# The first attention of a two-layer tower: layer-norm root as one GpSimd power, features of two token tiles turned in one run, tokens from one product of 512 columns

## Chip, cores and metric

One core of a Trainium2 chip runs the whole program in one launch. The metric is the device time of the execution in microseconds (us). The time before is the median of three runs.

## The reference, cut to what matters

64 batches of 256 integer tokens are turned into 56 features each (sines, cosines, a logarithm), multiplied by a weight to 256 channels, and passed through two layers. Only the first step and the first attention are touched by the change:

```python
raw = feats.reshape(*values.shape, 7 * K)                # 56 features of a token
h = (einsum('bsf,df->bsd', raw, W) + b) * mask           # mask: token > 0

xn = _layernorm(h)                                       # (x - m) / sqrt(v + 1e-5)
q = k = v = xn.reshape(B, S, 16, 16).transpose(0, 2, 1, 3)
w = where(causal, q @ k.T / sqrt(16), min)
h = h + softmax(w) @ v
... = _layernorm(h)                                      # input of the quantised FFN
```

The rest (a quantised gated FFN, a top-64 sparse attention, a gated FFN with token shift) is not touched.

## The kernel before

The program is a row of phases with a barrier between them: setup, first attention (`attn0_phase`), three phases of the FFN, its last product with the projections, the top-k, and the second attention. Each engine has its own hand-written program in each phase; semaphores order them. The order of work on an engine is thus exactly the order in its code.

**Setup** computes the features of all tokens and writes them to DRAM. One batch is two tiles (`KT` = 2) of 128 tokens; a row of the DRAM array holds a token of each tile, 64 columns per tile, of which 57 carry something (56 features and the mask, which multiplies the bias row of `tok_wT`). The other seven are zero. `G.tok_wT` is the weight, 57 rows by 256 columns.

**The first attention** runs over the 64 batches, two per trip of a hardware loop; the first three or four batches and the last few are written out. Each engine's `body(at)` works on several batches at once:

- TensorE: `scores(at, g)` for four groups of four heads (L624, and the causal mask added at L628), `turned` (L613: the next queries and keys turned to put channels on partitions), `values` (L643), `tokens(at+2)` (L602: the product that makes the tokens two batches ahead), `back` (L652: half of the attention's output turned back to tokens on partitions), `x2_turned` (L662: normalised result turned), and last `feats_turned(at+3)` (L596: the features of a batch three ahead turned, as two transposes).
- ScalarE: the exponentials (L741), and copies out of PSUM (`qk` L733, `oT` L747, `featT` L714, `h0` L721, `xT` L752), and `high` (L727), the f16 rounding of the normalised tokens `xv`.
- VectorE: `norm0(at+1)` (L494 into `a_xv`), `added(at-1, 1)` (L818, L819, L824: the second half of the heads divided by its sums and added to h1), `parts(at+1)` (L809 to L811, which the turn L613 of the next batch waits for), moments of h0 of batch at+2 and of h1 of batch at-1 (L461, L464), the roots of both in one chain (`norm.roots`), `norm1(at-1)` (L494 into `a_x`), `added(at, 0)`, and a maximum (L837).
- GpSimd: a copy of h0 to h1 (L576), which waits for the store of h1 two batches back. SyncE: loads of features (L540), stores of h1 (L544) and of the turned result (L546).

`norm.roots` adds EPS to the variance (L469) and calls `newton_rsqrt`: a shift, a subtraction from a constant (L435, L436) and three rounds of three instructions (L443 to L445), each waiting for the one before. It works on 128x4: two tiles of h0 and two of h1. The other phases already use one `ALU.pow` on GpSimd for their norms, on 128x2 (L1467, L1958).

Of the kernel before, what the change touches and what calls it, by code (L numbers as in the profile page):

```python
# [165 lines left out]
def flat(ap):  # L166
    return ap.rearrange("p a b -> p (a b)")
# [14 lines left out]
def setup_phase(nc, sem, G, ids, consts, w_tok, b_tok, ffn_w, l1_w, mu_r, mu_k, w_score):  # L182

    with ExitStack() as own:
        def tmp(name, shape, dt=F32):
# [24 lines left out]
            sem("feats_ready"), sem("feats_out"))  # L210

# [30 lines left out]
        with nc.Block() as block:  # L242
            @block.sync
            def _(sp):
# [12 lines left out]

                sp.wait_ge(feats_ready, 1)
# [3 lines left out]
                sp.wait_ge(bias_in, 16)  # L262

            @block.gpsimd
            def _(pool):
# [13 lines left out]
                g.memset(feats[:], 0.0).then_inc(feats_zero, 1)  # L279

# [219 lines left out]
def attn0_phase(nc, sem, G):  # L500
    with ExitStack() as own:
        def tmp(name, shape, dt=F32):
# [3 lines left out]
        featT = tmp("featT", [RAW + 1, KT, P])  # L506
# [11 lines left out]
        norm = Norm(tmp, 2)  # L518
        largest = tmp("largest", [P, NB])
# [11 lines left out]
            "xT_out0", "xT_out1", "dve_step", "dve_waited", "pe_waited", "pool_waited", "h1_begun", "init", "x2_seen", "amax_ready")}  # L531
        G4, PR = 4, 8

        with nc.Block() as block:
# [27 lines left out]
            @block.gpsimd  # L562
            def _(pool):
                g = nc.gpsimd
                g.memset(xv[:].rearrange("p s k h d -> p (s k h) d")[:, :, HD:32], 0.0).then_inc(S["init"], 1)
                pool.wait_ge(S["init"], 1)
                g.memset(xv[:].rearrange("p s k h d -> p (s k h) d")[:, :, HD:HD + 1], 1.0).then_inc(S["init"], 1)

                def body(at):

                    wait(pool, S["h0_ready"], at.count(1, 1))
                    wait(pool, S["x2_ready"], at.count(1, -1))
                    wait(pool, S[f"h1_out{at.slot}"], at.half(16))

                    pool.sem_inc(S["pool_waited"], 1)
                    g.tensor_copy(h1[:, at.slot], h0[:, at.slot]).then_inc(S["h1_begun"], 1)  # L576

                over_batches(pool, body, 3, 1)
# [3 lines left out]
                pool.wait_ge(S["init"], 3)  # L582

            @block.tensor
            def _(pe):
                mm, turn = nc.tensor.matmul, nc.tensor.transpose

                def feats_turned(at):
# [6 lines left out]
                    for kt in range(KT):  # L595
                        ins = turn(psB[0:RAW + 1, kt, 0:P], feat[:, at.slot, kt * 64:kt * 64 + RAW + 1], G.ident[:])  # L596
                    ins.then_inc(S["featT_turned"], 1)

                def tokens(at):
                    wait(pe, S["featT_ready"], at.count(1, 1))  # L600
                    for kt in range(KT):
                        ins = mm(psB[:, kt, :], featT[:, kt, :], G.tok_wT[:], start=True, stop=True)  # L602
                    ins.then_inc(S["h0_summed"], 1)
# [103 lines left out]
            def _(act):  # L707
                a = nc.scalar

                def feats_copied(at):  # L710
# [3 lines left out]
                    a.copy(featT[:], psB[0:RAW + 1, :, 0:P]).then_inc(S["featT_ready"], 1)  # L714
# [78 lines left out]
            def _(dve):  # L793
# [18 lines left out]

                def added(at, half):
# [26 lines left out]
                def body(at):  # L840
# [5 lines left out]
                    if has_next:  # L846
                        norm0(nxt)
# [19 lines left out]
                dve.wait_ge(S["init"], 2)  # L867
                for n in range(2):
                    dve.wait_ge(S["h0_ready"], n + 1)
                    norm.moments(steps, v, 1, h0[:, n])  # L870
                    norm.roots(steps, v, 1, 2)
                    if n == 0:
                        norm0(At(0))
                        parts(At(0))
# [1205 lines left out]
def tower(nc, x, tok_consts, tok_w, tok_b, w_gate, w_up, w_down, wq, wk, wv, wo, w_score, w_r, w_k, w_v, mu_r, mu_k, out):  # L2080
    with ExitStack() as ctx:
# [15 lines left out]
        G.tok_wT = sb("tok_wT", [RAW + 1, D])  # L2097
        G.l1_wT = [sb(f"{n}T", [P, DH, D]) for n in ("wq", "wk", "wv", "wo", "w_r", "w_k", "w_v")]
# [63 lines left out]
```

## Time and profile before

| | |
|---|---|
| median of three runs | 3623.25 us (3622.71 to 3626.46) |
| the profiled execution | 3626.54 us |
| its span, first to last instruction | 3624.8 us |
| granted TensorE clock, mean | 0.958 |
| first attention, from its first transpose to its last reduction | 103.7 to 915.5 us |
| busy share of the whole span | TensorE 87%, VectorE 78%, ScalarE 59%, GpSimd 14% |

The shares are means over stages with different limits; for a change in the first attention its own stretch is to be read. In the rows, PE is TensorE, ACT ScalarE, DVE VectorE, POOL GpSimd, SP SyncE, and L with a number is the line of the kernel. Tiles of this phase begin with `a_`; numbers in names are left out, so `a_h` stands for h0 and h1, and `a_x` for x2.

### The profile page before, as it was taken

The numbers are of one execution on the slowest core, as the hardware profiler recorded it, in microseconds if no ns is written. First come the engines' busy times: TensorE is split into PE (matmuls) and PEld (weight loads), VectorE is DVE, ScalarE is ACT, GpSimd is POOL, SyncE is SP. The second block draws the span as 40 slices with busy tenths as digits, with TensorE's granted clock in tenths as the row PEclk, the third lists the DMA queues.
The fourth block names the chain that finished last, engine by engine and source line by source line (L and its number), as shares of the span: only waits on it lengthen the run. The fifth ranks groups of instructions, "written<-read, shape, count | busy, mean of one in ns | idle before, by whom it ended". The sixth has DMA issues, their size and how long they took to land. (4 is left out here: it accounts for less than half of the span.)

```text
span 3624.8 us, 104271 instructions
## 1 busy us (share of the span) xinstructions
PE 3151.9 (87%) x38291; PEld 2517.5 (69%) x38291; DVE 2823.3 (78%) x5429; ACT 2132.1 (59%) x3298; POOL 514.3 (14%) x346
## 2 busy tenths in 40 slices
PE   1799999999899788788879999994599999999998
PEld 1455655665788677577668888884477777777776
DVE  8577777777666899888868888887777777777775
ACT  1688888888455677688844444452244444444444
POOL 1000000000000577500001111110011111111111
PEclk6799999999999999999989999997699999999999
DMA  1211111111577788788867767762223323333331
GB/s 57 64 47 46 51 47 46 50 48 47 214 257 256 271 320 321 271 324 321 322 224 245 243 241 246 245 238 108 76 99 107 107 89 107 94 102 107 95 101 57
DMA packets 191592, 571.60 MB, mean 158 GB/s; under 512 B 21793, under 2 KB 60066, under 8 KB 191394
## 3 DMA queue, kind: packets, MB, share of 16 engines
q1 hardware_dynamic: 191394, 568.55, 44.8%
q8 instruction: 174, 2.85, 0.3%
q14 instruction: 24, 0.20, 0.0%
HBM read 278.01 MB, written 290.46 MB: 157 GB/s over the span
## 5 line engine op out<-in xcount | busy, mean ns | idle before, releaser
L741 ACT ACTIVATE a_e<-a0ps_scores 128x768 f32<-128x768 f32 x512 | 386.8, 807 | 63.6 <-PE a0ps_scores L628 59.3
L896 PE MATMUL pps_ps<-p_xhl,w_upT_hi 128*128 128x256 f16 x1536 | 257.9, 274 | 64.0 <-DVE p_xhl L911 63.8
L2002 DVE RECIPROCAL b_rec<-bps_sums 128x512 f32<-128x512 f32 x64 | 214.9, 3358 | 126.4 <-issue 117.8
L896 PE MATMUL sps_ps<-s_xhl,w_upT_hi 128*128 128x256 f16 x1536 | 257.9, 274 | 58.6 <-DVE s_xhl L911 58.6
L1348 PE MATMUL dps_down<-w_downT_hi,d_ohl 128*128 128x256 f16 x1536 | 275.8, 275 | 15.1 <-DVE d_ohl L1492 15.1
L896 PE MATMUL gps<-g_xhl,w_gateT_hi 128*128 128x256 f16 x1536 | 254.7, 274 | 13.4 <-DVE g_xhl L911 13.4
L1136 POOL TENSOR_TENSOR s_gs<-s_gi,s_sq 128x1536 int32<-128x1536 int32 x64 | 221.3, 3457 | 103.8 <-DVE s_sq L1115 103.8
L643 PE MATMUL a0ps_values<-a_e,a_xv 128*32 128x256 f32 (+1 forms) x4096 | 220.4, 333 | 0.2 <-ACT a_e L741 0.2
L896 PEld LDWEIGHTS pps_ps<-p_xhl,w_upT_hi 128*128 128x128 f16 x1536 | 146.1, 98 | 98.2 <-ACT p_ui L1209 49.1
L1348 PE MATMUL dps_down<-w_downT_lo,d_ohl 128*128 128x256 f16 x768 | 211.1, 275 | 0.0
L896 PEld LDWEIGHTS sps_ps<-s_xhl,w_upT_hi 128*128 128x128 f16 x1536 | 148.2, 98 | 90.4 <-issue 59.7
L896 PE MATMUL sps_ps<-s_xhl,w_upT_lo 128*128 128x256 f16 x768 | 210.6, 274 | 0.0
L896 PE MATMUL pps_ps<-p_xhl,w_upT_lo 128*128 128x256 f16 x768 | 210.5, 274 | 0.0
L896 PE MATMUL gps<-g_xhl,w_gateT_lo 128*128 128x256 f16 x768 | 209.9, 273 | 0.0
L975 ACT COPY g_gate<-gps 128x512 f32<-128x512 f32 x192 | 112.5, 586 | 118.2 <-PE gps L896 118.2
L1888 ACT COPY b_mxT<-bps_sums 128x128 f32<-128x128 f32 x64 | 17.0, 266 | 275.7 <-PE bps_sums L1762 275.7
L1958 POOL TENSOR_TENSOR b_y<-b_var,b_power 128x2 f32<-128x2 f32 x64 | 60.8, 949 | 832.3 <-DVE b_var L2016 832.3
L1348 PEld LDWEIGHTS dps_down<-w_downT_hi,d_ohl 128*128 128x128 f16 x1536 | 151.6, 99 | 34.1 <-DVE d_ohl L1492 15.3
L896 PEld LDWEIGHTS gps<-g_xhl,w_gateT_hi 128*128 128x128 f16 x1536 | 148.2, 98 | 39.0 <-issue 12.6
L1424 ACT CAST d_kv<-dps_kv 128x1024 bf16<-128x1024 f32 x64 | 64.8, 1012 | 183.6 <-PE dps_kv L1373 183.6
L1467 POOL TENSOR_TENSOR d_y<-d_var,d_power 128x2 f32<-128x2 f32 x64 | 91.5, 1430 | 541.1 <-DVE d_var L1503 541.1
L999 DVE TENSOR_REDUCE g_amax<-g_gate 128x1 f32<-128x1536 f32 x64 | 112.2, 1753 | 67.8 <-ACT g_gate L975 67.8
(270 smaller groups left out, 8560.7 us busy)
## 6 DMA issues: line engine op xcount, KB each, us to landing
gate_dram<-g_gate SPq DMA_DIRECT2D x64, 768.0 KB, 3.6
s_gate<-gate_dram SPq DMA_DIRECT2D x64, 768.0 KB, 4.9
gated_dram<-s_gs SPq DMA_DIRECT2D x64, 768.0 KB, 3.6
p_gs<-gated_dram SPq DMA_DIRECT2D x64, 768.0 KB, 5.0
prod_dram<-p_prod SPq DMA_DIRECT2D x64, 768.0 KB, 3.7
d_prod<-prod_dram SPq DMA_DIRECT2D x64, 768.0 KB, 5.8
kv_dram<-d_kv SPq DMA_DIRECT2D x64, 768.0 KB, 3.6
b_kv<-kv_dram SPq DMA_DIRECT2D x64, 768.0 KB, 5.5
```

The source lines that it names most:

```text
L643: ins = mm(out, xv[:, at.slot, part, 4 * g + h, :], ee[:, 256 * part:256 + P * part], start=part == 0 and g % 2 == 0, stop=True, skip_grou ...
L741: a.activation(e[:, n % 4], psS[:, 2 * pr:2 * pr + 2, 0:384], ACT.Exp, scale=ATT_SCALE).then_inc(S["exp_ready"], 1)
L896: ins = mm(out[:, t], w[:, dh, t * P:(t + 1) * P], x[:, dh, :], start=n == 0, stop=n == 3 * DH - 1)
L975: a.copy(gate[:, at.slot, b * 512:(b + 1) * 512], ps[:, 4 * at.slot + b].rearrange("p t q -> p (t q)")).then_inc(S["gate_ready"], 1)
L999: steps.after(v.tensor_reduce(amax[:, 1:2], gate[:, at.slot], AX.X, ALU.max, apply_absolute_value=True))
L1136: nc.gpsimd.tensor_tensor(gs[:, u], gi[:, u], sq[:, u], ALU.mult).then_inc(S["gs_ready"], 1)
L1348: ins = mm(psD[:, u, kt, :], ohl[:, u, part, t, cols], w[:, t, :], start=n == 0, stop=n == 3 * FT - 1)
L1424: a.copy(kv[:, u, :, 0, :], psKV[:]).then_inc(S["part0_ready"], 1)
L1467: g.tensor_tensor(norm.y[:], norm.var[:], power[:], ALU.pow).then_inc(S["root_ready"], 1)
L1888: a.copy(mxT[:], psD[:, 0:P]).then_inc(S["mxT_ready"], 1)
L1958: g.tensor_tensor(norm.y[:, 0:KT], norm.var[:, 0:KT], power[:], ALU.pow).then_inc(S["root_ready"], 1)
L2002: steps.after(v.reciprocal(rec[:], psD[:]))
```

## The change

1. `norm.roots` is no longer called in this phase. VectorE writes the variance (`variances`), GpSimd raises it to -0.5 (`roots`), and VectorE waits for `root_ready` ahead of `norm1(at-1)` and of `norm0(at+1)`. `norm1(at-1)` is moved behind `added(at, 0)`.
2. `feats_turned` turns both tiles of a batch in one transpose of 128 columns; tile 0 then stands on partitions 0 to 56 of `featT`, tile 1 on 64 to 120.
3. `tokens` is one product with `G.tok_both`, 128 rows by 512 columns: a copy of `tok_wT` for each tile on its own rows and columns, and zeros elsewhere. It is made in the setup by a memset and two DMAs.

```diff
@@ setup, SyncE @@
+                sp.wait_ge(bias_in, 16)
+                sp.wait_ge(act_ev, 1)
+                sp.wait_ge(both_zero, 1)
+                for kt in range(KT):
+                    sp.dma_start(G.tok_both[64 * kt:64 * kt + RAW + 1, kt], G.tok_wT[:]).then_inc(both_in, 16)
+
                 sp.wait_ge(feats_ready, 1)
...
@@ setup, GpSimd @@
                 g.memset(feats[:], 0.0).then_inc(feats_zero, 1)
+                g.memset(G.tok_both[:], 0.0).then_inc(both_zero, 1)
...
@@ first attention, GpSimd @@
-                def body(at):
+                def h1_copied(at):
...
+                def roots(n, i0, i1):
+
+                    wait(pool, S["var_ready"], n)
+                    c = slice(i0 * KT, i1 * KT)
+                    g.tensor_tensor(norm.y[:, c], norm.var[:, c], power[:, c], ALU.pow).then_inc(S["root_ready"], 1)
+
+                def body(at):
+                    has_this = at.j is not None or at.off < NB
+                    has_second = at.j is not None or at.off + 2 < NB
+                    has_last = at.j is not None or at.off > 0
+                    if has_this:
+                        h1_copied(at)
+                    roots(at.count(1, 3), 0 if has_last else 1, 2 if has_second else 1)
...
@@ first attention, TensorE @@
-                    for kt in range(KT):
-                        ins = turn(psB[0:RAW + 1, kt, 0:P], feat[:, at.slot, kt * 64:kt * 64 + RAW + 1], G.ident[:])
-                    ins.then_inc(S["featT_turned"], 1)
+                    turn(psB[:, 0, 0:P], feat[:, at.slot, :], G.ident[:]).then_inc(S["featT_turned"], 1)
...
-                    for kt in range(KT):
-                        ins = mm(psB[:, kt, :], featT[:, kt, :], G.tok_wT[:], start=True, stop=True)
-                    ins.then_inc(S["h0_summed"], 1)
+                    mm(flat(psB[:]), featT[:], flat(G.tok_both[:]), start=True, stop=True).then_inc(S["h0_summed"], 1)
...
@@ first attention, ScalarE @@
-                    a.copy(featT[:], psB[0:RAW + 1, :, 0:P]).then_inc(S["featT_ready"], 1)
+                    a.copy(featT[:], psB[:, 0, 0:P]).then_inc(S["featT_ready"], 1)
...
@@ first attention, VectorE @@
+                def variances(i0, i1):
+
+                    c = slice(i0 * KT, i1 * KT)
+                    v.tensor_scalar(norm.var[:, c], norm.aggr[:, c, 1], EPS, None, ALU.add).then_inc(S["var_ready"], 1)
+
...
                     if has_next:
+                        wait(dve, S["root_ready"], at.count(1, 2))
                         norm0(nxt)
...
-                    if has_last or has_second:
-                        norm.roots(steps, v, 0 if has_last else 1, 2 if has_second else 1)
-                    if has_last:
-                        norm1(last)
+                    variances(0 if has_last else 1, 2 if has_second else 1)
                     if has_this:
                         added(this, 0)
                     if has_last:
+                        wait(dve, S["root_ready"], at.count(1, 3))
+                        norm1(last)
                         x2_largest(last)
```

On VectorE, from the variance of one batch to the maximum behind it, before (`a_t` and `a_y` are the Newton steps, `a_rec`, `a_an`, `a_h` the half addition; the nine rows of the three rounds are cut to the first three):

```order
L469 TENSOR_SCALAR a_var<-a_aggr 128x4
L435 TENSOR_SCALAR a_t<-a_var 128x4
L436 TENSOR_SCALAR a_y<-a_t 128x4
L443 TENSOR_TENSOR a_t<-a_y 128x4
L444 SCALAR_TENSOR_TENSOR a_t<-a_t,a_var 128x4
L445 SCALAR_TENSOR_TENSOR a_y<-a_t,a_y 128x4
...
L494 TENSOR_SCALAR a_x<-a_h,a_aggr,a_y 128x256 x2
L818 RECIPROCAL a_rec<-a0ps_back 128x16
L819 TENSOR_TENSOR a_an<-a0ps_back,a_rec 128x256
L824 TENSOR_TENSOR a_h<-a_an,a_h 128x2x128
L837 TENSOR_REDUCE a_largest<-a_x 128x1
```

The same place of the changed kernel, whose lines have moved down (L841 is the variance, L848 to L854 the half addition, L502 the norm):

```order
L841 TENSOR_SCALAR a_var<-a_aggr 128x4
L848 RECIPROCAL a_rec<-a0ps_back 128x16
L849 TENSOR_TENSOR a_an<-a0ps_back,a_rec 128x256
L854 TENSOR_TENSOR a_h<-a_an,a_h 128x2x128
L502 TENSOR_SCALAR a_x<-a_h,a_aggr,a_y 128x256 x2
L867 TENSOR_REDUCE a_largest<-a_x 128x1
L502 TENSOR_SCALAR a_xv<-a_h,a_aggr,a_y 128x16x16 x2
```

The eleven steps are gone, and the half addition stands between the variance and the norm that needs its root.

On TensorE, from the end of one batch into the next, before (a row is one instruction of the code, and each f32 product is two passes in the trace, each transpose one):

```order
L652 MATMUL a0ps_back<-ident,a_oT 128x128 x4
L643 MATMUL a0ps_values<-a_e,a_xv 32x256 x4
L643 MATMUL a0ps_values<-a_e,a_xv 32x128 x4
L596 MATMUL a0ps_misc<-ident,a_feat 57x128 x2
L624 MATMUL a0ps_scores<-a_qk 128x256 x8
```

And in the changed kernel, where L677, L668, L624 and L649 are the same four places:

```order
L677 MATMUL a0ps_back<-ident,a_oT 128x128 x4
L668 MATMUL a0ps_values<-a_e,a_xv 32x256 x4
L668 MATMUL a0ps_values<-a_e,a_xv 32x128 x4
L624 MATMUL a0ps_misc<-ident,a_feat 128x128
L649 MATMUL a0ps_scores<-a_qk 128x256 x8
```

One transpose stands where two stood; nothing has changed its place. The token product, between L613 and L652, goes from `x2` of 128x256 to one of 128x512 in the same way.

## Rows read from the trace of the kernel before

**Rows 1.** Windows of three stretches: start:end, length, busy us (count) by engine, clock, DMA.

```profile
100.00:130.00 30.00, 19.62 (x158) 11.60 (x158) 13.03 (x58) 13.39 (x22) 2.38 (x4) 0.53 0.06 16
500.00:850.00 350.00, 318.66 (x5051) 209.99 (x5048) 265.62 (x967) 309.16 (x510) 20.11 (x29) 1.00 0.13 49
```

**Rows 2.** The longest wait of VectorE, 160 to 850 us: total us, times, longest.

```profile
DVE a_rec L818 <- PE a0ps_back L652: 101.4, 56, 2.2
```

**Rows 3.** Timeline of TensorE, a round and more: start, us, what, idle before, releaser.

```profile
603.22 0.51 PE L624 MATMUL a0ps_scores<-a_qk 32*128 32x256 f16 x16 [0.46 <-ACT a_e L741]
...
604.43 1.13 PE L602 MATMUL a0ps_misc<-tok_wT,a_featT 57*128 57x256 f32 x4
605.49 0.66 PE L652 MATMUL a0ps_back<-ident,a_oT 128*128 128x128 f32 x4
...
608.62 0.39 PE L613 MATMUL a0ps_turned<-ident,a_hl 128*128 128x128 f16 x4 [0.70 <-DVE a_hl L811]
...
611.43 0.61 PE L652 MATMUL a0ps_back<-ident,a_oT 128*128 128x128 f32 x4
611.97 0.86 PE L643 MATMUL a0ps_values<-a_e,a_xv 128*32 128x256 f32 x16
612.76 0.43 PE L596 MATMUL a0ps_misc<-ident,a_feat 128*57 128x128 f32 x2
613.12 0.51 PE L624 MATMUL a0ps_scores<-a_qk 32*128 32x256 f16 x16
...
615.55 0.51 PE L624 MATMUL a0ps_scores<-a_qk 32*128 32x256 f16 x16 [0.37 <-ACT a_e L741]
...
619.19 0.51 PE L624 MATMUL a0ps_scores<-a_qk 32*128 32x256 f16 x16
```

**Rows 4.** Timeline of ScalarE in the same stretch and the next batch.

```profile
611.19 1.51 ACT L741 ACTIVATE a_e<-a0ps_scores 128x768 f32<-128x768 f32 x2 [0.18 <-PE a0ps_scores L628]
...
613.99 1.51 ACT L741 ACTIVATE a_e<-a0ps_scores 128x768 f32<-128x768 f32 x2 [0.40 <-PE a0ps_scores L628]
...
616.94 0.62 ACT L727 CAST a_hl<-a_xv 128x512 f16<-128x512 f32 x1 [0.47 <-DVE a_xv L494]
```

**Rows 5.** Timelines of VectorE and, last row, of GpSimd there.

```profile
606.18 0.26 DVE L818 RECIPROCAL a_rec<-a0ps_back 128x16 f32<-128x16 f32 x1 [1.95 <-PE a0ps_back L652]
...
610.78 0.17 DVE L469 TENSOR_SCALAR a_var<-a_aggr 128x4 f32<-128x4 f32 x1
...
613.17 0.74 DVE L494 TENSOR_SCALAR a_x<-a_h,a_aggr,a_y 128x256 f32<-128x256 f32 x2
...
614.56 0.85 DVE L824 TENSOR_TENSOR a_h<-a_an,a_h 128x256 f32<-128x256 f32 x1
...
616.17 0.73 DVE L494 TENSOR_SCALAR a_xv<-a_h,a_aggr,a_y 128x256 f32<-128x256 f32 x2
...
614.52 0.62 POOL L576 COPY a_h<-a_h 128x512 f32<-128x512 f32 x1 [11.30 <-DMA h_dram<-a_h]
```

**Rows 6.** The two powers on GpSimd, by tile: duration min/median/max in ns.

```profile
L1958 POOL TENSOR_TENSOR b_y<-b_var,b_power x64: 691/963/968, 2599.5 to 3597.1; 128x2 f32<-128x2 f32 x64
...
L1467 POOL TENSOR_TENSOR d_y<-d_var,d_power x64: 692/1407/1514, 1862.8 to 2477.8; 128x2 f32<-128x2 f32 x64
```

**Rows 7.** TensorE in another stage: f32 passes, four to a row.

```profile
2105.32 1.03 PE L1373 MATMUL dps_kv<-wkT,d_xT 128*128 128x256 f32 x4
2106.19 1.03 PE L1373 MATMUL dps_kv<-wvT,d_xT 128*128 128x256 f32 x4
```

**Rows 8.** SyncE's queue in the setup: the last DMA it issues there.

```profile
87.30 0.39 SPq L259 DMA_DIRECT2D feats_dram<-feats  x1
```

**Rows 9.** Start of the attention, ScalarE: the third feature copy.

```profile
112.16 0.37 ACT L714 COPY a_featT<-a0ps_misc 57x256 f32<-57x256 f32 x1 [0.78 <-PE a0ps_misc L596]
```

**Rows 10.** End of the attention, VectorE: the last variance and the last norm.

```profile
910.91 0.17 DVE L469 TENSOR_SCALAR a_var<-a_aggr 128x2 f32<-128x2 f32 x1
...
913.29 0.73 DVE L494 TENSOR_SCALAR a_x<-a_h,a_aggr,a_y 128x256 f32<-128x256 f32 x2
```

More of the change, by code:

```diff
@@ L210, in setup_phase @@
             sem("feats_ready"), sem("feats_out"))
+        both_zero, both_in = sem("both_zero"), sem("both_in")
         NM = NCONST + 1
@@ L261, in _ @@
                 sp.wait_ge(feats_out, 16)
-                sp.wait_ge(bias_in, 16)
+                sp.wait_ge(both_in, 16 * KT)
             @block.gpsimd
@@ L505, in attn0_phase @@
         feat = tmp("feat", [P, 2, KT * 64])
-        featT = tmp("featT", [RAW + 1, KT, P])
+        featT = tmp("featT", [P, P])
         h0 = tmp("h0", [P, 2, KT, D])
@@ L518, in attn0_phase @@
         norm = Norm(tmp, 2)
+        power = tmp("power", [P, 2 * KT])
         largest = tmp("largest", [P, NB])
@@ L530, in attn0_phase @@
             "back_turned", "back_used", "h1_ready", "x2_ready", "xT_turned", "xT_ready", "h1_out0", "h1_out1",
-            "xT_out0", "xT_out1", "dve_step", "dve_waited", "pe_waited", "pool_waited", "h1_begun", "init", "x2_seen", "amax_ready")}
+            "xT_out0", "xT_out1", "dve_step", "dve_waited", "pe_waited", "pool_waited", "h1_begun", "init", "x2_seen", "amax_ready",
+            "var_ready", "root_ready")}
         G4, PR = 4, 8
@@ L566, in _ @@
                 pool.wait_ge(S["init"], 1)
+                g.memset(power[:], -0.5).then_inc(S["init"], 1)
+                pool.wait_ge(S["init"], 2)
                 g.memset(xv[:].rearrange("p s k h d -> p (s k h) d")[:, :, HD:HD + 1], 1.0).then_inc(S["init"], 1)
-                def body(at):
+                def h1_copied(at):
                     wait(pool, S["h0_ready"], at.count(1, 1))
@@ L576, in body @@
                     g.tensor_copy(h1[:, at.slot], h0[:, at.slot]).then_inc(S["h1_begun"], 1)
-                over_batches(pool, body, 3, 1)
+                def roots(n, i0, i1):
[9 more added lines that the diff above has]
+                    roots(at.count(1, 3), 0 if has_last else 1, 2 if has_second else 1)
+                roots(1, 1, 2)
+                roots(2, 1, 2)
+                over_batches(pool, body, 3, 2)
+                body(At(NB))
                 pool.wait_ge(S["amax_ready"], 1)
                 g.partition_all_reduce(G.scale[:, 0:1], amax[:, 0:1], P, RMAX).then_inc(S["init"], 1)
-                pool.wait_ge(S["init"], 3)
+                pool.wait_ge(S["init"], 4)
             @block.tensor
@@ L864, in body @@
                     if has_last:
+                        wait(dve, S["root_ready"], at.count(1, 3))
+                        norm1(last)
                         x2_largest(last)
-                dve.wait_ge(S["init"], 2)
+                dve.wait_ge(S["init"], 3)
                 for n in range(2):
@@ L870, in _ @@
                     norm.moments(steps, v, 1, h0[:, n])
-                    norm.roots(steps, v, 1, 2)
+                    variances(1, 2)
                     if n == 0:
+                        dve.wait_ge(S["root_ready"], 1)
                         norm0(At(0))
@@ L2097, in tower @@
         G.tok_wT = sb("tok_wT", [RAW + 1, D])
+        G.tok_both = sb("tok_both", [P, KT, D])
         G.l1_wT = [sb(f"{n}T", [P, DH, D]) for n in ("wq", "wk", "wv", "wo", "w_r", "w_k", "w_v")]
```

## The prediction

> **What bounds the kernel now.** I read the busy shares of the stretches first. The first attention runs from about 104 to 915 us; in its steady part TensorE, ScalarE and VectorE are busy 91, 88 and 76 per cent at full granted clock [rows 1], so none is full and a loop through several engines must set the pace. The waits of 160 to 850 us name its joint: over 56 batches VectorE waits 1.81 us each for L652 [rows 2]. The timeline of one batch then gives the loop [rows 3 to 5], which the reader can walk:
> - TensorE starts the second scores of a batch at 603.22, runs without a pause through the token product L602 (604.43) to the turn back L652 (605.49), whose last record ends at 606.15.
> - VectorE has been idle 1.95 us for it, starts L818 at 606.18, and goes on through L824 and the copies to L811.
> - TensorE has been idle 0.70 us for L811, starts L613 at 608.62 and runs without a pause through the turn of the features L596 (612.76) to the first scores of the next batch (613.12).
> - ScalarE, idle 0.40, starts the exponentials at 613.99 and ends them at 615.50; TensorE starts the second scores at 615.55, after 0.37 of idleness.
>
> One round is 615.55 - 603.22 = 12.33 us. The Newton steps are not in it: VectorE does them between 610.95 and 613.17, and then still waits the 1.95 us for L652 before it is needed.
>
> **The root.** Removed: eleven VectorE steps behind the variance, which is written at 610.95 while the norm starts at 613.17, so 2.2 us a batch, 0.20 a step. Added: a GpSimd power. No row has it on four columns; on two it took 0.69 to 1.51 us, median 0.96 in one stage and 1.41 in another [rows 6]. Lower bound 0.69; if the arithmetic were all of it, four columns cost twice the worst, 3.0. I take 1.0. In the steady part its cover is complete: the variance is out at 610.95, and the new order has VectorE do the half addition (L818, L819, L824) before the norm, which needs the back turn that starts at 611.43. So 612.1 to about 613.3 for the addition, then norm, largest and the xv norm (0.65, 0.65, 0.73) to about 615.4, where it ended at 616.90 before. Gain in the round: nothing, since VectorE only waits longer for L652. The one wait of ScalarE for xv (0.47 before L727 at 616.94) goes; but the two exponentials behind L727 (1.5 us) end by about 619.0, and the scores that need them start at 619.19 with no idle time in their row, so nothing moves. On GpSimd the copy L576 is queued behind the power; it starts at 614.52 on a store's landing, over 2 us after the power, and its reader comes a batch later. L824, begun 0.04 behind that copy, took 0.85; afterwards the copy falls on the norm, whose cover is the same wait of 1.8 us.
>
> The Trainium skill, "SBUF — State Buffer", section "Who interferes with whom", says that a VectorE instruction with two SBUF inputs and a GpSimd instruction that reads SBUF hold each other up for a whole instruction. The 0.85 agrees. By that rule the worst is one blocked norm pair, which changes the sum by nothing.
>
> **The turn of the features.** Two transposes become one of 128 columns. Two took 0.36 from start to the next start (612.76 to 613.12), four took 0.54 (611.43 to 611.97), so one more costs 0.09 to 0.11 and the single one takes about 0.26. Saved: 0.10, and this lies in the round, with scores, exponentials and all behind it. Is something else ready to hold the scores at 613.02? They need the exponentials that end at 612.70, so 0.3 is left. ScalarE's copy of the result goes from 256 columns to 128 (it took 0.37 [rows 9], at most half of it goes), but ScalarE then waits 0.40 anyway.
>
> **The token product.** Four passes of 256 columns become two of 512, equally many columns. They took 1.06 (604.43 to 605.49). Elsewhere four such passes, each with new weights of 128 columns, follow the next four at 0.87, or 0.217 each [rows 7]. If this is all streaming, 512 columns take 0.43 and the product stays at 1.06. If half of it were the load, 0.107, a pass of 512 would take 0.107 + 0.22, and the product would lose two loads: 0.21. Nearest rows: one further f32 transpose, 128 columns, costs 0.09 to 0.11, which is just half of 0.217, whether its weights are 57 or 128 columns wide; with a load of 0.107 in front it would need more than 0.15. I take a saving of zero to 0.01, and keep 0.21 as a rival.
>
> The Trainium skill, "TensorE: Matmul & The Clock Gate", section "The mechanism", says that a weight load overlaps running matmuls only when its row group differs. Here both passes use all row groups, so by this rule the loads are exposed, and the sum would be that rival's.
>
> **Setup.** A GpSimd memset of 512 columns and two small DMAs. SyncE waits for the features until it issues their store at 87.30 [rows 8], and the weight is copied long before, so these hide in that wait; without it they would cost two issues of about 0.4.
>
> **The two ends.** At the start everything is one chain: turn, copy, product, copy, moments, root, norm, ScalarE's L727, first turn. TensorE is at half clock there (0.53 in the mean of 100 to 130 us [rows 1]), so each dropped transpose gives about 0.21, and each copy perhaps 0.10. Up to the third feature copy, at 112.16 before [rows 9], that is 2 x 0.31 + 0.21 = 0.83; L727 stands behind this copy, which is itself 0.10 shorter. The root is ready sooner than that. I take 0.9. At the end the last variance starts at 910.91 and the norm at 913.29, 2.21 us after the variance is written; then the turn and the last store, with nothing beside [rows 10]. A power of 0.7 to 1.4 with two hand-overs of about 0.07 leaves 0.84 to 1.54: saved 0.7 to 1.4, and I take 1.2.
>
> **The sum.** 61 feature turns stand inside rounds (three are done before the first): 61 x 0.10 = 6.1. Token product 61 x 0.005 = 0.3. Ends 0.9 + 1.2 = 2.1. Together 8.5 us. The profiled execution took 3626.54 us (3624.8 of span and 1.7 around it), so 3618.0; the median of the runs is 3623.25, 3.3 lower, and the same saving makes it **3614.8 us**, 0.23 per cent less. I count 0.2 per cent, 7.2 us or a time of 3616.0, as about what a measurement can tell from no change.
>
> **Rivals.**
> - The freed TensorE time is waited away. A loop that I have not seen (ScalarE is at 88 per cent) holds the batch, or the turn saves nothing because its fixed part is larger. For: the busy shares are high. Against: every start behind the turn follows the one ahead of it. Only the ends are left: 3623.25 - 2.1 = 3621.2.
> - The loads of the token product are exposed: 61 x 0.21 = 12.8 more, 3602. For: the 0.217 of a pass alone can be read either way. Against: the transposes' step of 0.09 to 0.11. (The Trainium skill's rule on row groups would give this rival.)
> - Slower: the power is late. The xv norm ended at 616.90. The copy L727 and the exponentials behind it leave 0.2 before they hold the scores of 619.19, and TensorE's 0.70 behind these scores takes the next: it decides once the xv norm ends after 617.8. Norm, largest and xv norm take 2.0, so once the power ends after 615.8, 4.8 us behind the variance. The doubled worst case is 3.0 and doesn't reach it. Were it 6.0, each batch would lose 1.2 less the 0.1 won: 61 x 1.1 - 2 = 65 more, 3688.
> - The change doesn't do what it says: excluded by the order of instructions, one transpose and one product.
>
> **How the numbers follow.** Forecast 0.70, waited away 0.16, exposed loads 0.09, late power 0.05. The forecast's own range follows from 0.08 to 0.12 a batch and 1.2 to 2.8 at the ends: 6.1 to 10.4 saved, 3613 to 3617, and a microsecond of scatter on each side, 3612 to 3618. The range of 8 in 10 reaches toward both gentle rivals: 3605 to 3620.5. Faster: three quarters of the forecast's chance (its range straddles 3616.0) plus the exposed loads, 0.53 + 0.09 = 0.62. Slower 0.05. Same 0.33.
>
> **What would show it.** Right: rounds of 12.22 to 12.24 us; the turn of the features 0.26 from start to start; the token product still 1.04 to 1.06; VectorE's wait for L652 at about 3 us; TensorE's waits of 0.70 and 0.4 still there. Waited away: one of those two grows by 0.10. Exposed loads: the product at about 0.85. Late power: VectorE waits for GpSimd in front of a norm in every batch. The forecast is wrong if the turn step is not in the round, or the clock steps up later at the start because TensorE has less to do.

## The result, and the profile after

The change makes the kernel faster, by three times what was forecast.

| | us | runs |
|---|---|---|
| before | 3624.76 (3622.71 to 3626.46) | 4 |
| after | 3598.78 (3595.85 to 3610.27) | 4 |
| after : before | 0.9934 (95% interval 0.9911 to 0.9958) | |
| forecast | 3614.8, range 3605 to 3620.5 | |

So 26 us went where 8.5 had been summed. Measured again beside later experiments, the changed kernel took 3601.29 us (3597.11 to 3603.58, 4 runs) against 3627.11, ratio 0.9925 (0.9907 to 0.9943): 25.8 us. The profiled execution of after is its longest, 3610.27 us; its last stage, which the change does not touch, took 1056.5 us from first to last matmul, where that stage took 1047.7 in the profile of before and 1049.7 in the second profile of after. Over all profiles below it lies between 1040.8 and 1056.5, which is most of the scatter of the runs. The attention is where the gain lies: from its first matmul to its last 811.1 us before and 784.1 after.

The same two stretches as [rows 1]; the columns are stretch, length, busy us (instructions) of TensorE, its weight loads, VectorE, ScalarE and GpSimd, then granted clock, DMA share and GB/s:

```profile
100.00:130.00 30.00, 19.03 (x166) 9.52 (x166) 8.21 (x28) 14.25 (x24) 4.50 (x8) 0.58 0.06 17
500.00:850.00 350.00, 317.60 (x5132) 206.11 (x5124) 221.68 (x673) 311.70 (x527) 47.59 (x59) 1.00 0.14 50
```

VectorE is relieved of 44 us of 266 in the second stretch, TensorE of one only, and TensorE's clock is full in both kernels. A share of busy time tells nothing of the gain here. The timeline of TensorE does. One round after the change, to be laid beside [rows 3] (start, us, what, idle before and what ended it):

```profile
599.97 0.39 PE L638 MATMUL a0ps_turned<-ident,a_hl 128*128 128x128 f16 x4
600.19 1.08 PE L628 MATMUL a0ps_misc<-tok_both,a_featT 128*128 128x512 f32 x2
601.11 0.60 PE L677 MATMUL a0ps_back<-ident,a_oT 128*128 128x128 f32 x4
...
604.18 0.40 PE L638 MATMUL a0ps_turned<-ident,a_hl 128*128 128x128 f16 x4 [0.70 <-DVE a_hl L836]
...
608.32 0.33 PE L624 MATMUL a0ps_misc<-ident,a_feat 128*128 128x128 f32 x1
608.58 0.51 PE L649 MATMUL a0ps_scores<-a_qk 32*128 32x256 f16 x16
...
611.10 0.51 PE L649 MATMUL a0ps_scores<-a_qk 32*128 32x256 f16 x16 [0.46 <-ACT a_e L766]
...
612.21 1.08 PE L628 MATMUL a0ps_misc<-tok_both,a_featT 128*128 128x512 f32 x2
```

From product to product it is 612.21 - 600.19 = 12.02 us, and the waits of 0.70 and 0.46 are all there. The product takes 0.92 from its start to the next start, where [rows 3] had 1.06. The row ahead of it starts 0.22 before it. The feature turn takes 0.26.

A busy time includes the pipeline's end, so I compare starts. The table gives the mean step from the first matmul of a group to the first of the next, over the 50 to 53 batches that the records of 200 to 840 us show whole. A batch has 21 groups, and in 17 of them before and after agree to 0.002 us. These are the other four, and the batch as a whole, for before, after and four of the experiments below:

| step, ns | before | after | 128 rows | two products | power alone | 65 rows |
|---|---|---|---|---|---|---|
| feature turn to scores | 360 | 260 | 360 | 260 | 359 | 360 |
| parts' turn to token product | 317 | 223 | 223 | 223 | 317 | 223 |
| token product to turn back | 1058 | 914 | 919 | 919 | 1058 | 919 |
| turn back to values | 586 | 530 | 530 | 530 | 586 | 532 |
| batch | 12369 | 11976 | 12083 | 11984 | 12367 | 12084 |

The batch lost 0.393 us: 0.100 in the feature turn, as forecast, and 0.294 in the three steps at and around the token product. Times 61 that is 6.1 and 17.9 us, together 24.0 of the 26. (A 62nd token product stands in the first round, at half clock.)

VectorE and GpSimd in the steady part, for [rows 5]:

```profile
606.42 0.17 DVE L841 TENSOR_SCALAR a_var<-a_aggr 128x4 f32<-128x4 f32 x1
606.67 1.01 POOL L594 TENSOR_TENSOR a_y<-a_var,a_power 128x4 f32<-128x4 f32 x1 [7.95 <-DVE a_var L841]
...
607.64 0.26 DVE L848 RECIPROCAL a_rec<-a0ps_back 128x16 f32<-128x16 f32 x1 [1.04 <-PE a0ps_back L677]
...
608.94 0.74 DVE L502 TENSOR_SCALAR a_x<-a_h,a_aggr,a_y 128x256 f32<-128x256 f32 x2
```

The power of four columns takes 1.01 us and ends at 607.68, as VectorE begins the half addition (607.64); the norm follows 1.3 us later without a wait. The released time goes into waits, most of it into that for the turn back: 3.3 us a batch, where [rows 2] had 1.8; another 0.3 a batch is a new wait ahead of the xv norm. Over 200 to 850 us (total, times, longest):

```profile
DVE a_rec L848 <- PE a0ps_back L677: 179.0, 109, 2.3
```

At the start of the attention (the first root, and the first turn that waits for it) and at its end (for [rows 10]):

```profile
108.61 0.17 DVE L841 TENSOR_SCALAR a_var<-a_aggr 128x2 f32<-128x2 f32 x1
110.42 0.73 POOL L594 TENSOR_TENSOR a_y<-a_var,a_power 128x2 f32<-128x2 f32 x1 [7.17 <-issue]
...
113.88 0.61 PE L638 MATMUL a0ps_turned<-ident,a_hl 128*128 128x128 f16 x4 [2.41 <-DVE a_hl L836]
```

```profile
885.45 0.17 DVE L841 TENSOR_SCALAR a_var<-a_aggr 128x2 f32<-128x2 f32 x1
885.70 0.70 POOL L594 TENSOR_TENSOR a_y<-a_var,a_power 128x2 f32<-128x2 f32 x1 [7.29 <-DVE a_var L841]
886.43 0.73 DVE L502 TENSOR_SCALAR a_x<-a_h,a_aggr,a_y 128x256 f32<-128x256 f32 x2 [0.81 <-POOL a_y L594]
...
887.22 1.11 PE L687 MATMUL a0ps_misc<-ident,a_x 128*128 128x128 f32 x4 [3.77 <-DVE a_x L502]
887.92 0.22 DVE L909 TENSOR_REDUCE a_amax<-a_largest 128x1 f32<-128x64 f32 x1
...
892.14 0.38 POOL L610 PARTITION_ALL_REDUCE scale<-a_amax  x1 [5.75 <-issue]
```

At the start the variance is out at 108.78, yet the power begins at 110.42: GpSimd stood 7.17 us with nothing that it waited for ("issue") before its first power. In the nine profiles of kernels whose power has nothing added to it this gap is 6.6 to 7.3 us, and the power begins 0.7 to 1.6 us behind its variance. At the end the norm comes 0.98 us behind the start of the variance, where it was 2.38. But the next instruction of GpSimd, the all-reduce of the scale, now comes 5.75 us after the power with nothing but "issue" between, and 4 us after its input is there (888.14). In the trace of before, where no power ran in this phase, it began 0.1 us behind its input.

### The profile page after: what moved, and what is told of

Its sections match the earlier page's. It is cut to its first block and busy times, and to the rows that moved or that the text cites. A ratio compares the mean times of both kernels' runs of the same rounds, so it can differ in the third digit from the quotient of the medians.

```text
span 3608.6 us, 102550 instructions
## 1 busy us (share of the span) xinstructions
PE 3130.5 (87%) x38099; PEld 2495.3 (69%) x38099; DVE 2702.0 (75%) x4692; ACT 2116.0 (59%) x3298; POOL 570.8 (16%) x415
## 5 line engine op out<-in xcount | busy, mean ns | idle before, releaser
L668 PE MATMUL a0ps_values<-a_e,a_xv 128*32 128x256 f32 (+1 forms) x4096 | 220.2, 333 | 0.2 <-ACT a_e L766 0.2
L848 DVE RECIPROCAL a_rec<-a0ps_back 128x16 f32<-128x16 f32 x128 | 33.0, 258 | 212.8 <-PE a0ps_back L677 212.8
```

The costliest lines, as they stand in the source:

```text
L668: ins = mm(out, xv[:, at.slot, part, 4 * g + h, :], ee[:, 256 * part:256 + P * part], start=part == 0 and g % 2 == 0, stop=True, skip_grou ...
L848: steps.after(v.reciprocal(rec[:], heads[:, :, :, HD]))
```

## The experiments

Two theories of the 17.9 us. **Theory A**: a product with 57 rows uses TensorE's array in another arrangement than the 128-row work on both sides of it, and each change costs an emptied array and a weight load that nothing covers. **Theory B**: it is the merging, two products of 256 columns into one of 512. In the changed kernel both came at once.

### The depth of the product alone

The kernel before, with the weight and the turned features filled up with zeros to 128 rows:

```
-        featT = tmp("featT", [RAW + 1, KT, P])
+        featT = tmp("featT", [P, KT, P])
...
-                        ins = mm(psB[:, kt, :], featT[:, kt, :], G.tok_wT[:], start=True, stop=True)
+                        ins = mm(psB[:, kt, :], featT[:, kt, :], G.tok_full[:], start=True, stop=True)
...
-                    a.copy(featT[:], psB[0:RAW + 1, :, 0:P]).then_inc(S["featT_ready"], 1)
+                    a.copy(featT[0:RAW + 1], psB[0:RAW + 1, :, 0:P]).then_inc(S["featT_ready"], 1)
...
+        G.tok_full = sb("tok_full", [P, D])
```

> The kernel before, with one thing changed: the contraction of the token product is filled up with zeros from 57 to 128 rows (features' turned tile and weight both 128 rows deep), still two products of 256 columns, still two feature turns, roots still on VectorE. Theory A (the 57-row product makes TensorE leave the 128-row arrangement of the turns beside it and come back, and each change costs an emptied array and a load that nothing covers): the product takes the same passes, yet the step from the turns ahead of it to the product falls from 0.317 to about 0.22 us, the step over the product from 1.058 to about 0.91, the step behind it from 0.586 to 0.53; the batch falls from 12.37 by about 0.29 to 12.08 us and the run by about 18 to 3606 us (3603 to 3609). Theory B (the gain comes from one product of 512 columns in place of two of 256): all steps as before, the batch 12.37, the run within 2 us of before.

Measured: 3610.76 us (3609.43 to 3614.37, 4 runs) against 3627.54, ratio 0.9954 (0.9938 to 0.9971), 16.8 us. TensorE's timeline, from the turn ahead of the product on:

```profile
605.57 0.39 PE L620 MATMUL a0ps_turned<-ident,a_hl 128*128 128x128 f16 x4
605.79 1.08 PE L609 MATMUL a0ps_misc<-tok_full,a_featT 128*128 128x256 f32 x4
606.71 0.60 PE L659 MATMUL a0ps_back<-ident,a_oT 128*128 128x128 f32 x4
607.24 0.86 PE L650 MATMUL a0ps_values<-a_e,a_xv 128*32 128x256 f32 x16
```

Still four passes of 256 columns, and the three steps are 0.22, 0.92 and 0.53. Multiplying with 71 more rows of zeros took 0.286 off the batch. The steps and the batch are those of theory A; the run is 1.8 us above its 3603 to 3609. Theory B said no change.

The weight loads show one half of what theory A says. This is the load for the turn back behind the product, in the trace of before and in this one (PEld is the weight load):

```profile
605.48 0.42 PEld L652 LDWEIGHTS a0ps_back<-ident,a_oT 128*128 128x128 f32 x4 [0.33 <-issue]
```

```profile
606.50 0.58 PEld L659 LDWEIGHTS a0ps_back<-ident,a_oT 128*128 128x128 f32 x4
```

Behind 128 rows it begins 0.21 us ahead of its first matmul (606.71), while the product runs. Behind 57 rows it begins together with it (605.49 in [rows 3]), after 0.33 us without any load. So the load isn't covered there. That the array is emptied as well is not shown: the rows give no sign of it but the time.

### The merging alone

The changed kernel, its product split again:

```
-                    mm(flat(psB[:]), featT[:], flat(G.tok_both[:]), start=True, stop=True).then_inc(S["h0_summed"], 1)
+                    for kt in range(KT):
+                        ins = mm(psB[:, kt, :], featT[:], G.tok_both[:, kt, :], start=True, stop=True)
+                    ins.then_inc(S["h0_summed"], 1)
```

> The changed kernel, with the token product split again into two products of 256 columns, each of 128 rows. Theory A (depth of the contraction): the step over the product stays at 0.91 us (at most 0.02 more), the batch at 11.98, the run within 2 us of the changed kernel. Theory B (one product in place of two): the step over the product goes back towards 1.06 and those on both sides by 0.15 together, the batch to 12.27, the run 18 us above the changed kernel.

Measured: 3599.71 us (3598.55 to 3601.74, 4 runs), ratio 0.9924 (0.9908 to 0.9941), beside the 0.9925 of the changed kernel.

```profile
599.92 0.39 PE L640 MATMUL a0ps_turned<-ident,a_hl 128*128 128x128 f16 x4
600.14 1.08 PE L629 MATMUL a0ps_misc<-tok_both,a_featT 128*128 128x256 f32 x4
601.06 0.60 PE L679 MATMUL a0ps_back<-ident,a_oT 128*128 128x128 f32 x4
```

Four passes or two are all the same: 919 and 914 ns. The merging was worth 0.005 us a batch, just the value that the prediction took for it, and theory B is out. The two loads saved were hidden.

### The root alone

The kernel before with GpSimd's power and VectorE's new order only (that part of the diff, nothing else).

> The kernel before with the root by GpSimd's power and the new order of VectorE's steps alone; features turned in two turns and multiplied in two products of 57 rows as before. The prediction's step (the root is off the chain in the loop): the batch stays at 12.37 us, and only the ends move: the start by about 0.5 less, the last norm by 1.4 less, the reload of GpSimd's configuration ahead of the all-reduce by 0.8 more; the run 1 us faster than before, between 0.3 faster and 2.5 faster. The rival, that the power brings the large gain: 20 to 26 us faster.

Measured: 3624.21 us (3619.53 to 3636.76, 10 runs), ratio 0.9992 (0.9982 to 1.0003): 3.3 us less in the medians, where 1 (0.3 to 2.5) was expected, but no difference by the interval, and a batch of 12.367 us. Its timeline has the 57-row product as it was before, and the same turn back behind 128-row work for comparison:

```profile
604.89 0.39 PE L634 MATMUL a0ps_turned<-ident,a_hl 128*128 128x128 f16 x4
605.21 1.13 PE L623 MATMUL a0ps_misc<-tok_wT,a_featT 57*128 57x256 f32 x4
606.27 0.66 PE L673 MATMUL a0ps_back<-ident,a_oT 128*128 128x128 f32 x4
606.86 0.86 PE L664 MATMUL a0ps_values<-a_e,a_xv 128*32 128x256 f32 x16
...
611.99 0.39 PE L634 MATMUL a0ps_turned<-ident,a_hl 128*128 128x128 f16 x4
612.21 0.61 PE L673 MATMUL a0ps_back<-ident,a_oT 128*128 128x128 f32 x4
612.75 0.86 PE L664 MATMUL a0ps_values<-a_e,a_xv 128*32 128x256 f32 x16
```

The parts' turn is followed after 0.32 by the 57-row product, and after 0.22 by a 128-row turn. The turn back takes 0.59 behind the 57 rows and 0.54 behind 128. The price stands in these rows, and the trace of before has the same pattern.

By the batches of the table the parts add up: 0.286 for the depth, 0.002 for the root, 0.100 for the feature turn and 0.005 for the merging are 0.393.

### Where the price begins: 65 rows

The same as the first experiment, with 65 rows in place of 128:

```
-        featT = tmp("featT", [P, KT, P])
+        featT = tmp("featT", [65, KT, P])
...
-        G.tok_full = sb("tok_full", [P, D])
+        G.tok_full = sb("tok_full", [65, D])
```

> The kernel before with the contraction of the token product filled up with zeros from 57 to 65 rows only, else as in the run with 128 rows. Theory A1 (the price is that of the arrangement for at most 64 rows: a product of 57 is given 64 of the array's rows, one of 65 the whole array): the full gain, steps of 0.223, 0.92 and 0.53 us, the batch 12.08 us, the run 3607 to 3613. Theory A2 (the price comes from any product that leaves rows of the array unused, or grows with them): the steps 0.317, 1.06 and 0.586 as before, the batch 12.3 to 12.37, the run within 4 us of before.

Measured: 3610.34 us (3609.05 to 3616.18, 5 runs), ratio 0.9955 (0.9940 to 0.9970); 128 rows gave 0.9954.

```profile
605.61 0.39 PE L620 MATMUL a0ps_turned<-ident,a_hl 128*128 128x128 f16 x4
605.83 1.08 PE L609 MATMUL a0ps_misc<-tok_full,a_featT 65*128 65x256 f32 x4
606.75 0.60 PE L659 MATMUL a0ps_back<-ident,a_oT 128*128 128x128 f32 x4
```

Eight more rows are as good as 71. So the price doesn't grow with the unused rows: it is gone somewhere between 57 and 65 rows.

The Trainium skill, "TensorEngine Tiling (Array Packing)", section "Key Properties", says that a change of tiling mode, not just of the tile, drains TensorE. The page lists a configuration of 64 rows. The runs agree with it: the price is gone with 65 rows. The page gives no cost of a change; here it is 0.29 us for going there and back.

### A product of 57 and one of 128 rows, added

The changed kernel with one small product more, 64 columns, ahead of the token product:

```
+                    mm(psB[:, 0, 0:64], featT[0:57, :], G.tok_both[0:57, 0, 0:64], start=True, stop=True)
                     mm(flat(psB[:]), featT[:], flat(G.tok_both[:]), start=True, stop=True).then_inc(S["h0_summed"], 1)
```

> The changed kernel with one small extra product of 57 rows and 64 columns ahead of each token product; its result is overwritten, so the output is that of the changed kernel. Theory A (the depth sets a price beside the columns): the steps around it are those of the old product: 0.317 us from the turns ahead, an exposed first load, and an emptied array between it and the 128-row product; the batch is 0.45 to 0.6 us above the changed kernel's 11.98, and 0.2 to 0.35 us above that of the twin with 128 rows. Theory B: as its twin, within 0.03 us.

and its twin with 128 in place of 57:

> The twin: the same small extra product of 64 columns with 128 rows (the same data, and zeros). Theory A: no price beside its two passes of 64 columns with loads of 128 columns, some 0.1 to 0.2 us; the step ahead of it stays at 0.223 us; the batch 12.08 to 12.18 us. Theory B: as the one with 57 rows.

Measured, one run each: 3627.94 us with 57 rows, 3608.67 with 128; batches of 12.480 and 12.200 us.

```profile
609.52 0.39 PE L639 MATMUL a0ps_turned<-ident,a_hl 128*128 128x128 f16 x4
609.83 0.43 PE L628 MATMUL a0ps_misc<-tok_both,a_featT 57*128 57x64 f32 x2
610.20 1.13 PE L629 MATMUL a0ps_misc<-tok_both,a_featT 128*128 128x512 f32 x2
```

```profile
608.87 0.39 PE L639 MATMUL a0ps_turned<-ident,a_hl 128*128 128x128 f16 x4
609.09 0.39 PE L628 MATMUL a0ps_misc<-tok_both,a_featT 128*128 128x64 f32 x2
609.31 1.08 PE L629 MATMUL a0ps_misc<-tok_both,a_featT 128*128 128x512 f32 x2
```

The same two passes cost 0.503 us with 57 rows and 0.224 with 128. The difference of the batches, 0.280, is within 0.01 of that of the old product (0.294 less the 0.005 of the merging), though this product has an eighth of its columns: close to a fixed price. The twin cost a little more than expected (0.224, where 0.1 to 0.2 stood, so its batch is above the 12.08 to 12.18); its two passes of 64 columns are no shorter than two of 128 would be (four transposes of 128 columns take 0.443 further on).

### A root that comes late

An extra power of 17 columns, or of 36, that the real one waits for; nothing uses its result:

```
+        late = tmp("late", [P, 3, 17])
...
+                    g.tensor_tensor(late[:, 2], late[:, 0], late[:, 1], ALU.pow).then_inc(S["late"], 1)
+                    wait(pool, S["late"], m)
                     g.tensor_tensor(norm.y[:, c], norm.var[:, c], power[:, c], ALU.pow).then_inc(S["root_ready"], 1)
```

> The changed kernel with an extra power of 17 columns on GpSimd, whose result nothing uses, that the real one must wait for: the root comes some 3 us later, about 4.3 us behind its variance. The prediction's cover (a root may end up to 4.8 us behind the variance): the batch stays at 11.98 us, and the loop loses nothing; only the two ends grow, by about 3 us each. The rival (the cover is thinner, because GpSimd or VectorE has something else to do there): the batch grows by 1 to 3 us, 60 to 180 us in all.

> The same with 36 columns: the root some 6 us later, about 7.3 us behind its variance, 2.5 us past the bound of 4.8. The prediction's cover: the batch grows by about 2.5 us (1.5 to 3.5), the run by about 155 us, and VectorE waits for the root where it waited for the turn back. If the cover is much wider than worked out: no growth.

Measured, one run each: 3622.39 and 3825.94 us; batches of 12.229 and 15.30. With 17 columns:

```profile
607.77 0.17 DVE L848 TENSOR_SCALAR a_var<-a_aggr 128x4 f32<-128x4 f32 x1
...
612.25 0.74 DVE L502 TENSOR_SCALAR a_x<-a_h,a_aggr,a_y 128x256 f32<-128x256 f32 x2 [2.29 <-POOL a_y L601]
...
613.73 0.73 DVE L502 TENSOR_SCALAR a_xv<-a_h,a_aggr,a_y 128x256 f32<-128x256 f32 x2
```

```profile
608.03 3.05 POOL L599 TENSOR_TENSOR a_late<-a_late 128x17 f32<-128x17 f32 x1 [6.32 <-DVE a_var L848]
611.15 1.01 POOL L601 TENSOR_TENSOR a_y<-a_var,a_power 128x4 f32<-128x4 f32 x1
```

The power now ends 4.39 us behind the start of the variance, VectorE waits for it in every batch, and the batch grows by 0.25. With 36 columns it ends 7.47 behind (the extra power took 6.13) and the batch grows by 3.32. From one to the other the root is 3.08 later and the batch 3.07 longer: past the bound every microsecond counts in full. Run back to no growth, the cover ends at 4.39 - 0.25 = 4.14 or 7.47 - 3.32 = 4.15 us behind the variance. So there is a cover, as the prediction said, and a thinner one than its 4.8 us; 0.39 of the difference is as much as the round itself became shorter. The other 0.3 is in the rows above: from the power's end (612.16) to that of the xv norm (614.46) it takes 2.30, where the prediction had 2.0. (With 36 columns TensorE's granted clock is 0.938 in the mean over the program, where the others have 0.96; within this attention it is 0.90 to 0.95, yet the batch stays at 15.28 and 15.32 in turn throughout, so its length isn't the clock's.) With 36 columns the run is 227 us above the changed kernel, where 155 was expected, as the batch grew by 3.32 and not 2.5. Neither expectation of the shorter delay held exactly: no growth was forecast, and 1 to 3 us by the rival. The real power takes 1.26 of the 4.15 us.

### The order of the work

If a change of arrangement costs, then an order with fewer of them is worth trying. In the changed kernel the turn of the features stands between values (128 rows, 32 columns of the array) and scores (32 rows), the turn back just ahead of the values. Now behind the turn back:

```
                     back(at, 0)
-                    values(at, 2)
                     if at.j is not None or at.off + 3 < NB:
                         feats_turned(at.plus(3))
+                    values(at, 2)
```

> The changed kernel with the feature turn placed ahead of the values of group 2 (right behind the turn back) instead of behind them, so that one 128-row piece of work fewer stands between pieces of 32 rows (values, turn, scores become turn, values, scores). Theory A (each change of arrangement costs): a change into and out of the 128-row arrangement is gone, the step around the feature turn (0.26 us) falls by 0.1 to 0.2, the batch to 11.8 to 11.9 and the run by 6 to 12 us below the changed kernel. Theory B: the order of the same instructions costs nothing by itself, so the run is within 2 us of the changed kernel. The values of group 2 then start 0.2 us later, which the wait for their exponentials covers or not.

Measured: 3589.78 us (3587.97 to 3594.55, 4 runs), ratio to before 0.9900 (0.9883 to 0.9916); the batch 11.826, 0.150 less than after.

```profile
600.48 0.61 PE L677 MATMUL a0ps_back<-ident,a_oT 128*128 128x128 f32 x4
600.92 0.27 PE L624 MATMUL a0ps_misc<-ident,a_feat 128*128 128x128 f32 x1
601.12 0.86 PE L668 MATMUL a0ps_values<-a_e,a_xv 128*32 128x256 f32 x16
```

The turn back takes 443 ns to the feature turn where it took 536 to the values, and the feature turn 203 to the values where it took 260 to the scores. The one transpose costs 0.11 now; before it was 0.26. The instructions are the same. Theory A in its wider form: the steps of this phase from whole-array work into work on 32 columns carry 0.09 to 0.10 us, and those into work on 32 rows 0.15.

The turn of x2 stood alike. Two places for it were tried, both on top of this. First ahead of the parts' turn, where TensorE waits 0.70 us:

```
+                    if at.j is not None or at.off > 1:
+                        x2_turned(at.plus(-2))
                     if has_next:
                         turned(at.plus(1), 0)
                     values(at, 1)
-                    if at.j is not None or at.off > 1:
-                        x2_turned(at.plus(-2))
```

> The kernel with the feature turn moved, and now the turn of the second norm's output (x2, four passes, 0.59 us) moved too: ahead of the parts' turn for group 0 of the next batch, where TensorE waits 0.70 us for VectorE, instead of behind the values of group 1. It then stands between pieces of 128 rows and inside a wait. Theory A (changes of arrangement cost, and the turn fills the wait): 0.15 us for the change of arrangement, as the feature turn's move gave, and up to 0.59 for the wait; the batch falls from 11.83 to 11.1 to 11.3 us, the run to 3550 (3545 to 3560). Theory B (order costs nothing, only the wait is filled): 0.55 to 0.59, the batch 11.25. The rival: ScalarE's copies and exponentials, which stand close together, become the bound, and less than half of it comes: the batch above 11.5.

Measured: 3567.64 us (3561.86 to 3573.97, 4 runs) against 3627.11, ratio 0.9835 (0.9816 to 0.9853), the fastest version of all, 1.65 per cent under before. The batch is 11.449.

```profile
606.09 0.60 PE L687 MATMUL a0ps_misc<-ident,a_x 128*128 128x128 f32 x4
606.96 0.40 PE L638 MATMUL a0ps_turned<-ident,a_hl 128*128 128x128 f16 x4 [0.27 <-DVE a_hl L836]
```

The turn went into the wait whole: its 0.586 are gone from where it stood (they hold the 0.15 for the change of arrangement, which the expectation of 11.1 counted once more), and the parts' turn starts as late behind the masks as ever (1.314 us). But 0.209 came back: the first scores of the next batch, 0.790 behind the values before, now come 0.999 behind. Expected were 11.1 to 11.3, so the step missed by that wait, and the run is 7.6 us above its 3560.

Then right behind the parts' turn, `x2_turned` between `turned(at.plus(1), 0)` and `values(at, 1)`:

> The same with that turn right behind the parts' turn instead of ahead of it: between 128-row pieces, but not inside the wait. Theory A: only the change of arrangement goes, 0.15 us, the batch 11.68 and the run 9 us below the kernel with the feature turn moved. Theory B: no change, 11.83.

Measured: 3598.62 us (3594.95 to 3602.89, 4 runs), ratio 0.9919 (0.9902 to 0.9937): back at the changed kernel, the batch 11.973 where 11.68 was expected. The order itself saved 0.06 (the step from the parts' turn to the values grew by 0.527, while 0.586 went behind them), not 0.15, and the same wait of 0.208 ahead of the first scores came up. The waits show what it is for (total, times, longest; 200 to 850 us):

```profile
PEld a0ps_scores L649 <- ACT a_e L766: 58.7, 108, 0.7
```

In the changed kernel the weight loads of the scores waited for exponentials 54 times, once a batch, now twice. With x2's turn out from between the values and the last scores of a batch, TensorE is ahead of ScalarE at the first scores of the next batch.

Why only 0.06? The same two steps elsewhere in the batch, from a parts' turn to a turn back and from there to values, take 0.223 and 0.536; here, with x2's turn between, they take 0.283 and 0.569, together 0.093 more. The single passes place it. x2's first pass begins 0.08 or 0.135 us behind the last of the parts' turn, in most batches by turns, where 0.056 is usual, and its second 0.14 or 0.16 behind its first, where 0.11 is usual. Its last pass is followed by the values after 0.20, as other whole-array turns are. So the change of arrangement did save 0.15, and 0.09 was lost ahead of x2's first two passes, just behind TensorE's wait. What holds those passes isn't shown.

The changed kernel on the same chip, beside these two:

> The changed kernel once more, on the same chip as the two above, for their comparison: 3597 to 3602 us, the batch 11.98.

It took 3601.29 us, batch 11.977.

## Why the prediction was wrong

- **The loop: right.** Only steps inside it changed the batch, the waits of 0.70 and 0.4 stayed, and each saved step of TensorE moved the next batch forward by itself. The rival in which the time is waited away is out.
- **The root: right in the loop.** Worth nothing there; the power of four columns took 1.01 us where 1.0 was taken from between 0.69 and 3.0. Alone it gave 0.002 us a batch.
- **The turn of the features: right.** 0.100 forecast, 0.100 measured, 6.1 us in all.
- **The token product: this is the step that failed.** "I take a saving of zero to 0.01" was right for what it was worked out for, the merging (0.005 when it is done alone). It left out that the edit also changes the depth of the product from 57 to 128 rows, and that the depth of 57 has a price of its own outside the columns: 0.094 ahead of the product, 0.144 over it (0.139 without the merging), 0.056 behind it, 0.294 together and 17.9 us over 61 batches. I costed the 1.06 of [rows 3] as columns and loads, although four passes elsewhere took 0.87 [rows 7], and my own 0.43 for 512 columns makes 0.87 for two passes, not the 1.06 at which I let the product stay. Also, the turn back behind this product took 0.05 longer than the other one of the same batch (605.49 and 611.43 in [rows 3], 0.66 and 0.61 busy). Those 0.19 and 0.05 were in view, and nothing in the prediction accounts for them.
- **The exposed loads: the right size for a wrong reason.** That rival gave 3602, near the 3598.78 measured. By its mechanism two loads fewer would have made the product 0.85, and splitting it again would have cost them; it is 0.914, and split 0.919. The Trainium skill's rule on row groups, which the prediction quotes, would have exposed these loads; the trace decides, and two loads more cost 0.005.
- **The two ends: the second one mis-sized.** Forecast 0.9 and 1.2. At the start the first turn of the parts came at 113.88 where it came at 114.35. Counted from the first transpose (103.83 and 103.68) it is 0.62 sooner, and 0.90 in the second profile of after. In the first profile ScalarE's f16 rounding (L727 before, L752 after) waited 0.18 for the xv norm, whose power had come late; in the second it stood right behind the feature copy, as forecast. At the end the norm came 1.40 sooner, more than the 1.2; but from x2's turn to the first matmul of the next stage it took 10.72 us where it took 9.95, because the all-reduce was late: 0.77 of the 1.40 was given back. Neither delay was among the prediction's steps.
- **The sum.** The next stage's first matmul comes 26.1 us sooner (924.0 and 897.9). The token product of the first round is 0.6 sooner, and 61 rounds later that of the last is 24.8 sooner: 24.0 by the steps, and 0.25 because the second round (13.09 us from product to product before, 12.45 after) runs less of its time at half clock. TensorE's granted clock between 125 and 130 us is 0.70 before and 0.98 after; the prediction named the opposite, a clock that steps up later, as a danger. Then come 0.2 behind the last product, 1.4 less 0.8 at the norm and the all-reduce, and 0.4 in the last two batches that I did not assign.
- **The late power: sound as a rival.** It exists, with full slope, but beyond 4.15 us behind the variance, not 4.8.

## What to carry to other kernels

When an edit changes the shape of a matmul, cost the steps on both sides of it too, start to start, and compare a group with the same kind of group behind another neighbour: a small product of 57 rows between whole-array work cost 0.29 us for its shape, more than a quarter of its own time, and zeros up to 65 rows removed that. Keep work of one shape together, and put what has no deadline into a wait that another engine ends; but look which engine is caught up with next, as here ScalarE took back 0.21 of 0.59. An edit that does two things at once has to be costed as two.

## What was not expected of the hardware

- A 57-row product among 128-row work costs 0.28 to 0.29 us more than one of 128 rows, with 64 columns as with 512; with 65 rows it costs nothing extra. Whole-array transposes followed by work on 32 columns: 0.09 to 0.10 a step; on 32 rows: 0.15.
- Loads of 128 columns of f32 weights hide behind running matmuls of the same rows: four passes of 256 columns, each with its load, take 0.005 us longer than two passes of 512.
- GpSimd's first power came 7.17 us of "issue" after the instruction before it (6.6 to 7.3 over nine profiles), and the all-reduce behind the last power 5.75 us (5.7 to 6.2), with its input ready 4.0 us before it began. Its powers took 0.70 (2 columns), 1.01 (4), 3.05 (17) and 6.13 us (36): some 0.16 a column, and 0.37 fixed.
